# Four hand-placed loads of ScalarE's function tables in a two-layer attention and expert kernel

## The edit

Every automatic load is dropped, since the kernel now names its own. One set that has both Ln and Exp is loaded at the start and after the last Silu of layer 0; Silu's set is loaded in both layers behind the last Exp of the heads, ahead of the remaining copies. The calls of Ln on an unused element go.

```diff
+def load_exps(nc):
+    nc.scalar.preload_act_table_set("natural_log_exp_and_others")
+
+def load_silus(nc):
+    nc.scalar.preload_act_table(ACT.Silu)
...
-    def scalar_load_ln(self, nc):
-
-        nc.scalar.activation(self.unused[:], self.eps[:], ACT.Ln)
...
         @block.scalar
         def _(act):
+            load_exps(nc)
             act.wait_ge(norm.sem.has_eps, 1)
-            norm.scalar_load_ln(nc)
             for h in range(HALVES):
                 norm.scalar_square(nc, act, h)
             norm.scalar_rstd(nc, act)
...
                 if h == 3 and layer == 0:
                     router.scalar(nc, act)
+            load_silus(nc)
             copy_spread(PAIRS - 2)
             for i in range(TILES):
                 copy_turned(HEADS - 2, i)
...
             nc.scalar.activation(GATE[:, :, self.w.half(h)], self.down_ps[:, :, self.w.half(h)], ACT.Silu).then_inc(s.gated, 1)
+        load_exps(nc)
...
             act.wait_ge(ahead, LOADED_AHEAD)
-            norm.scalar_load_ln(nc)
             for h in range(HALVES):
                 norm.scalar_square(nc, act, h)
             folds.scalar(nc, act, 0, 0)
             folds.scalar(nc, act, 1, 1)
             norm.scalar_rstd(nc, act)
-            norm.scalar_load_ln(nc)
             folds.scalar(nc, act, 2, 2)
             lut_leaves(nc, act, g, lut, LUT_BETWEEN[0])
             folds.scalar(nc, act, 3, 3)
```

More of the change, by code:

```diff
@@ L442, in __init__ @@
         self.squares, self.logs, self.rstd = k.sb("squares", [P, DC, w.T]), k.sb("logs", [P, w.T]), k.sb("rstd", [P, w.T])
-        self.eps, self.unused = k.sb("ln_eps", [P, 1]), k.sb("unused", [P, 1])
+        self.eps = k.sb("ln_eps", [P, 1])
         self.mean = [k.ps(f"mean_ps{h}", [P, SEQ]) for h in range(HALVES)]
```

## What the kernel has to compute

```python
x = L0_attn_x
xn = _layernorm(x, axis=-1)
s = _L0_attn_ref(xn, ...)            # rotary parts, softmax over the causal scores
g = _silu(_L0_ffn_ref(xn, ...))      # experts: silu(u @ Wgate + bgate) * u, softmax over the top 2
x = x + s * g
xn = _layernorm(x, axis=-1)
s = _L1_attn_ref(xn, ...)            # _rmsnorm on both latents, rotary parts, softmax
g = _silu(_L1_ffn_ref(xn, ...))      # silu(gate) * up, weights = lut[idx]
x = x + s * g
return x
```

## The kernel as it stood

| | |
|---|---|
| median of 3 runs | 414.48 us (413.04 to 415.82) |
| profiled execution | 411.69 us |
| span of its slowest core, core 7 | 409.5 us |
| spans of the 8 cores | 398.9 to 409.5 us |
| busy: TensorE matmul, weight load | 324.8 us (79%), 236.7 us (58%) |
| busy: ScalarE, VectorE, GpSimd | 241.1 us (59%), 209.8 us (51%), 115.0 us (28%) |
| table loads of ScalarE | 8, each 1.28 us |

### Profiler output for the unedited kernel

How to read it: one execution, slowest core, us unless ns; L and a number is a source line. 1 busy time by engine, 2 the same in 40 slices (tenths; PEclk the granted TensorE clock), 3 DMA queues, 4 the chain that set the end, 5 groups by cost and what they waited for, 6 DMA issues and landing times. The chain is left out here.

```text
span 409.5 us, 5602 instructions; the slowest of 8 cores (398.9 to 409.5 us)
## 1 busy us (share of the span) xinstructions
PE 324.8 (79%) x1727; PEld 236.7 (58%) x1727; DVE 209.8 (51%) x477; ACT 241.1 (59%) x620; POOL 115.0 (28%) x108
## 2 busy tenths in 40 slices
PE   4674856897697799897977878876699999879993
PEld 4553544575475567786867757543455555645451
DVE  1538666568566722459999944346433333411111
ACT  3475457776878555786867555747666666752100
POOL 1024441632643522264633100202342222100000
PEclk9887787988988999999999996968999999999999
DMA  5630123105000022285516044000000000000001
GB/s 152 201 129 3 46 71 118 47 19 160 10 0 5 1 85 85 70 281 169 149 48 214 2 124 135 0 0 0 2 1 2 0 2 0 2 0 2 0 0 43
DMA packets 12690, 24.36 MB, mean 59 GB/s; under 512 B 2272, under 2 KB 6768, under 8 KB 12656
## 3 DMA queue, kind: packets, MB, share of 16 engines
q1 hardware_dynamic: 12656, 23.96, 18.8%
HBM read 23.55 MB, written 0.41 MB: 58 GB/s over the span
## 5 line engine op out<-in xcount | busy, mean ns | idle before, releaser
L930 ACT ACTIVATE first_hd_probs<-first_hd_s_ps,first_hd_negmax 128x128 f32<-128x128 f32 (+2 forms) x96 | 45.0, 470 | 37.3 <-DVE first_hd_negmax L1003 36.9
L329 ACT ACTIVATE first_all_lut_leaf<-first_all_lut_bits,first_all_lut_table,first_all_lut_steps 128x268 f32<-128x268 uint8 x112 | 58.7, 598 | 0.0
L1003 DVE TENSOR_REDUCE first_hd_negmax<-first_hd_s_ps 128x1 f32<-128x128 f32 (+2 forms) x96 | 37.3, 418 | 39.0 <-PE first_hd_s_ps L832 38.0
L840 PE MATMUL first_hd_t_ps<-first_all_identity,first_hd_probs 128*128 128x128 f32 x192 | 36.0, 285 | 24.4 <-ACT first_hd_probsT L937 17.5
L840 PEld LDWEIGHTS first_hd_t_ps<-first_all_identity,first_hd_probs 128*128 128x128 f32 x192 | 21.8, 142 | 40.3 <-issue 28.0
L1066 POOL TENSOR_TENSOR first_hd_RS<-first_hd_RS,first_at0i_sin 128x384 f32<-128x384 f32 x16 | 16.7, 1044 | 80.2 <-DVE first_hd_RS L998 80.1
L937 ACT ACTIVATE first_hd_probsT<-first_hd_t_ps 128x128 f32<-128x128 f32 (+2 forms) x48 | 17.3, 388 | 19.3 <-PE first_hd_t_ps L840 19.2
L937 ACT ACTIVATE first_probsT<-first_hd_t_ps 128x128 f32<-128x128 f32 (+2 forms) x48 | 17.0, 385 | 14.8 <-PE first_hd_t_ps L840 14.8
L1066 POOL TENSOR_TENSOR first_hd_RS<-first_hd_RS,first_loaded_ahead 128x384 f32<-128x384 f32 x8 | 8.0, 996 | 61.2 <-DVE first_hd_RS L998 61.2
L997 DVE TENSOR_TENSOR first_all_gate<-first_hd_fold_ps,first_at0i_cos 128x384 f32<-128x384 f32 x16 | 8.8, 552 | 27.6 <-PE first_hd_fold_ps L78 27.6
L831 PE MATMUL first_hd_s_ps<-first_at0i_KE,first_hd_QE 128*128 128x128 f32 (+2 forms) x48 | 18.1, 485 | 5.8 <-POOL first_at0i_KO L1071 4.5
(11 more groups left out here) (250 smaller groups left out, 849.3 us busy)
## 6 DMA issues: line engine op xcount, KB each, us to landing
first_weights_to_fold<-in_fold SPq DMA_DIRECT2D x8, 640.0 KB, 4.2
first_at0i_stage_fold<-in_fold SPq DMA_DIRECT2D x8, 448.0 KB, 3.9
first_all_lut_index<-in_index SPq DMA_DIRECT2D x4, 536.0 KB, 4.6
first_at_moe_raw_up<-in_w_up SPq DMA_DIRECT2D x8, 256.0 KB, 3.6
first_at_moe_raw_gate<-in_w_gate SPq DMA_DIRECT2D x8, 256.0 KB, 3.5
first_at_moe_raw_down<-in_w_down SPq DMA_DIRECT2D x8, 256.0 KB, 2.7
first_at0i_stage_plain<-in_plain SPq DMA_DIRECT2D x8, 192.0 KB, 3.8
first_plain<-in_plain SPq DMA_DIRECT2D x1, 1024.0 KB, 7.9
```

What stands on the lines that cost most here:

```text
L329: nc.scalar.activation(out, lut_bits(g, 0, chunk), ACT.Identity, bias=g["table"][:, 2 * i:2 * i + 1], scale=g["steps"][:, i:i + 1]).then_i ...
L840: mm = nc.tensor.transpose(t_ps[n % 2][:, j * P:(j + 1) * P], PR[:, h % BACK, starts[i] + j, :], ident[:])
L930: nc.scalar.activation(PR[:, h % BACK, starts[i]:starts[i + 1], :], score(h, i).rearrange("p (j n) -> p j n", j=SEES[i]), ACT.Exp, bias=NM ...
L1003: nc.vector.tensor_reduce(NM[:, h % BACK, i:i + 1], score(h, i), AX.X, ALU.max, negate=True).then_inc(s.max_done, 1)
```

## On the chip

New time over old: 0.9853, so faster.

The kernel takes 406.68 us (median of 4 runs, 405.38 to 407.07) against 413.76 us before (4 runs, 411.22 to 415.82). The ratio is 0.9853, 95% interval 0.9819 to 0.9887: 6.1 us less, between 4.7 and 7.5. The medians themselves lie 7.1 us apart.

What follows compares the result with a forecast made beforehand. ScalarE (59% busy) was no bottleneck on average; removed loads count only where another engine waits. Terms 1.7 + 1.3 + 3.4 - 0.4 gave 6.0 us with the clock held, about 409 us; predicted 409.0 us, range 405.8 to 412.6.

Steps and rivals of the forecast that it cites:

- the load at the start: Start, load at 10.12 us: hidden, since VectorE normalises only after its index work ends at 14.28; no gain.
- those ahead of the two first Silus: Loads before each layer's first Silu: end at 165.4 and 369.2, before TensorE's results at 167.4 and 370.8; no gain.
- The load behind the last Silu of layer 0: Hand-placed load after the gate: hides behind VectorE, no cost.
- The wait ahead of fold 3: Stage between the layers: without two loads, TensorE's 2.85 us gap shrinks to 1.1 us, bringing 1.7 us.
- The clock: Behind that gap TensorE ran 7.7 us at 0.56 of 2.4 GHz; at full clock 4.3 us, 3.4 us less.
- The RMS norms' load: Stage between the layers, load at 262.7 before the Exp that VectorE, then TensorE, wait for: 1.3 us gained.
- The load in layer 1's tail: Hand-placed load beginning at 360.5 pushes the copies from 361.8 to 362.2: 0.4 us lost.
- The sum: Whole kernel: 1.7 + 1.3 + 3.4 - 0.4 = 6.0 us with the clock held, 2.6 without.
- The rival: Clock falls in another stretch, costing 3.4 us; tail loads cost 1.3 us each; 3.0 us won: 416.2 us. No separate chance.

## Looking back

### Why the prediction was right, and which terms were off

The main cause, outright: the kernel became faster because three table loads of 1.28 us left the stage between the two layers. There TensorE waited for ScalarE, and behind the longest wait it ran at half clock. With just these three loads put back into the changed kernel it took 412.91 us, against 413.33 us for the kernel before, measured beside it (ratio 0.9985, interval 0.996 to 1.001), and 406.68 us without them. The 406.68 us were measured beside 413.76 us for the kernel before.

A third to a half of what the stage gained is the clock. On the core that was slowest before, the stage fell from 34.5 to 28.0 us, and the parts add up. 3.2 us are clock: with 12 matmuls whose results nothing reads in TensorE's gap of the kernel before, and nothing else changed, the last latent of the queries is copied at 17.90 us of the stage instead of 21.09. 2.0 us are the shorter wait up to the same point (17.90 to 15.88), and 1.3 us the load ahead of the RMS norms' Exp. On the other three cores that own 384 tokens the clock's part is 1.7 to 2.9 us of 5.0 to 6.2. Filling the gap shortened the whole kernel by 4.1 us (413.33 to 409.20, interval 2.8 to 5.7), more than up to that copy. In its trace layer 1's heads took 96.4 to 96.6 us on all four cores, where two cores needed 97.8 before, so part of the clock's gain may lie behind the stage.

- **Loads without a wait behind them bring nothing.** It was forecast that the load at the start and those ahead of the two first Silus were hidden. That held. The time from layer 0's last Exp to its first Silu is 13.8 us before and after, that from the finish's first matmul to its first Silu 2.9 us (core 7). The load behind the last Silu of layer 0 is free too: from the first Silu to the stage between the layers it is 69.5 to 69.6 us before and after. At the start, core 7 of the changed kernel has its norm's Exps done by 10.9 us, yet VectorE normalises only at 16.18, behind the index work that waits for a DMA until 14.46:

```profile
10.34 0.60 ACT L498 ACTIVATE first_st_rstd<-first_st_logs 128x192 f32<-128x192 f32 x2
...
14.46 0.72 DVE L323 CAST first_all_lut_bits<-first_all_lut_index 128x1072 uint8<-128x1072 int32 x1 [2.15 <-DMA first_all_lut_index<-in_index]
15.21 1.05 DVE L329 TENSOR_SCALAR first_all_lut_bits<-first_all_lut_bits 128x268 int32<-128x268 int32 x4
16.18 1.02 DVE L479 TENSOR_TENSOR first_all_gate<-first_all_gate,first_st_rstd 128x384 f32<-128x384 f32 x2
```

- **The wait ahead of fold 3**, the fourth group of TensorE's matmuls that fold weights between the layers, was to shrink from 2.85 to 1.1 us, and fold 3 to move up by 1.7 us. It shrank to 0.83 us and fold 3 moved up by 2.0. This term was mis-sized by 0.3 us. About 0.1 us of it is the normalisation, which VectorE does ahead of its own copy: it moved up 1.4 us (from 8.24 to 6.82 us into the stage), not the load's 1.3. The Exp can now start before the Ln ahead of it has ended, 242.28 against 242.39, which a load between them had prevented. The rest is rounding: VectorE's copy ended at 246.58 before, and 1.3 us less is 245.3, not 245.4; TensorE then started 0.14 us behind the copy (244.04 to 244.18), not 0.2.
- **The clock** was to bring 3.4 us if it held at 2.4 GHz behind the shorter gap. In the profiled run it held on all four cores, and filling the gap brought 3.2 us on the core that the estimate was read from. It was 1.7 to 2.9 us on the other three, whose granted clock over the same 7.7 us was 0.78, 0.60 and 0.62 and not 0.56; one core's window was taken for all. That the clock held was in part luck. The ground for it was a pause of 1.6 us at the stage's start with the clock at 1.00 behind it; but with one load put back behind the norm's Exp, a pause of 1.34 us ahead of fold 3 was followed by 0.66 over 5 us on all four cores.
- **The RMS norms' load** was put at 1.3 us and costs 1.28 us on the core that was slowest before: from the copy of the last latent to VectorE's use of the RMS result it was 6.93 us and is 5.65. Put back alone, it delayed the same point by 1.3 us on the three cores whose clock held ahead of it. The Trainium skill, ScalarE: Activation LUTs, What ACT_TABLE_LOAD costs, gives 1283 ns for the load and with a drain about 2.66 us for a switch of sets. The 1283 ns agree with every load in these traces; a drain shows behind none that was read, as the Exp starts at 255.76, right behind a load that ends at 255.75. The measurement decides: 1.3 us a load. Reloads of the same set and the switches of the kernel before alike have no gap behind them (243.53 plus 1.28, and the Exp at 244.82).
- **The load in layer 1's tail** was to cost 0.4 us. The way from layer 1's last Exp to the first matmul of the finish grew from 8.1 to 8.5 or 8.6 us on the four cores.
- **The sum** was 6.0 us with the clock held, and 409.0 us was named. The ratio says 6.1 us (4.7 to 7.5), which agrees; the median of 406.68 us is 2.3 us lower than the number named. That number had been set half a microsecond above the sum, the kernel before was itself 0.7 us faster over four runs than over three, and the rest is within the spread of either kernel's runs. The traces give 4.6 to 7.1 us for the stage and layer 1's heads together, the 0.4 us of the tail included. The forecast put nothing for those heads but the tail; with it, they went from 96.5 to 97.0 us on two cores and from 97.8 to 96.9 or 97.0 on the two others. The rival, in which the clock falls in another stretch and the loads cost 1.3 us in each tail, didn't happen: the heads show no such loss, and the tail cost 0.4 us. Its 416.2 us were also added up wrong. They hold one load of 1.3 us; with the two that it names it is 414.48 + 3.4 + 2.6 - 3.0 = 417.5 us.

The Trainium skill, ScalarE: Activation LUTs, Table sets: the hidden batching unit, says that one set holds both Ln and Exp, so that Ln and then Exp need one load. The changed kernel shows that with its own load by hand. The automatic loads of the kernel before did not use it: there a load stands between the Ln and the Exp of every norm.

### What to carry to other kernels

Look at each table load for who waits behind it, not at ScalarE's busy share: three of eight loads made the whole gain here. Where Ln and Exp alternate, name one set that has both, and put the other set's load where ScalarE waits anyway; directly behind the last Exp in a tail where TensorE and ScalarE take turns it still cost 0.4 us. A wait on TensorE should be priced with the clock behind it, and on every core, as the same wait cost 1.7 to 3.2 us of clock here. If the work ahead can't be shortened, harmless matmuls in the gap bring back that part alone, here 4.1 us of 413.3.

### What the runs showed of the hardware that was not expected

Half clock followed far shorter pauses than 2.85 us. With one load put back behind the norm's Exp, TensorE paused 1.34 us, and the granted clock averaged 0.66 over the next 5 us on all four cores that own 384 tokens. The changed kernel, and the same kernel with one load put back ahead of the RMS norms' Exp, both pause 0.83 us there; the clock stayed at 1.00 on seven of their eight such cores and fell to 0.66 on the eighth. But the stage's own start, after a pause of 1.6 us, ran at 1.00 in every trace. So the length of the pause alone doesn't decide, and the changed kernel isn't safe from the loss: on the one core where it happened it cost 1.6 us up to the copy of the last latent (17.51 us against 15.87), and layer 1's heads then took 99.7 us there against 96.9 on the three others. What else decides was not tried, nor is it shown that the two losses belong together. The two levels are 1.2 and 2.4 GHz: the eight matmuls of fold 3 take 1.94 us at the one and 1.08 us at the other. The table of states in the Trainium skill, TensorE: Matmul & The Clock Gate, Part 1, What's actually happening, has these two levels. The 5 us behind the gap agree: 0.50 with the three loads put back, 1.00 after the change.
